# The eight transposes of a quarter, dealt out one by one between its matmuls

**Profile.** How to read it: one execution, slowest core, us unless ns; L and a number is a source line. 1 busy time by engine, 2 the same in 40 slices (tenths; PEclk the granted TensorE clock), 3 DMA queues, 4 the chain that set the end, 5 groups by cost and what they waited for, 6 DMA issues and landing times.

```text
span 1269.1 us, 16306 instructions
## 1 busy us (share of the span) xinstructions
PE 1233.1 (97%) x6080; PEld 1021.1 (80%) x6080; DVE 977.3 (77%) x1262; ACT 890.3 (70%) x1474; POOL 119.2 (9%) x164
## 2 busy tenths in 40 slices
PE   6999999999999999999999999999998999999998
PEld 5888888888888887787787787888887888888886
DVE  7998777787777888997888989574646956449887
ACT  5777777777777888777787787565536745348774
POOL 1010000000000223202112211010101000000000
PEclk9999999999999999999999999999998999999999
DMA  9877778878878977999999998785656868658794
GB/s 290 304 290 287 266 269 292 298 267 299 299 266 314 340 290 277 307 341 319 305 316 310 328 345 324 256 300 198 239 194 229 305 229 297 256 212 326 267 391 170
DMA packets 116655, 362.17 MB, mean 285 GB/s; under 512 B 5728, under 2 KB 12640, under 8 KB 116576
## 3 DMA queue, kind: packets, MB, share of 16 engines
q1 hardware_dynamic: 112352, 359.03, 78.9%
q10 hardware_dynamic: 4224, 2.10, 0.6%
HBM read 291.90 MB, written 69.21 MB: 285 GB/s over the span
## 4 chain that ended last, share of the span: by engine, by line
PE 45%; DVE 8%; ACT 3%; issue 2%; POOL 2%; POOLq 0%; ACTq 0%; DVEq 0%
PE psP L1116 12%; PE psT L1116 8%; PE psQ L1116 6%; PE psP L1118 6%; PE psT L1118 4%; PE psQ L1118 3%; DVE lo L1002 3%; PE psE L1127 1%; DVE lo L1031 1%; ACT acc L544 1%; ACT hi L665 1%; DVE x L790 1%; DVE hj_lo L1002 1%; DVE stats L754 1%; ACT hi L695 1%
## 5 line engine op out<-in xcount | busy, mean ns | idle before, releaser
L1031 DVE TENSOR_TENSOR lo<-raw,hi 128x1024 fp32r<-128x1024 f32 x231 | 276.7, 1221 | 117.4 <-ACT hi L695 116.7
L695 ACT ACTIVATE hi<-raw 128x1024 fp32r<-128x1024 f32 x231 | 240.5, 1057 | 127.9 <-PE psT L1118 75.5
L1116 PE MATMUL psP<-hi,h_hi 128*128 128x512 f32 x614 | 205.3, 415 | 6.9 <-DVE lo L1002 3.6
L878 DVE TENSOR_TENSOR lo<-stage,hi 128x1024 fp32r<-128x1024 f32 x128 | 156.2, 1220 | 70.2 <-ACT hi L592 69.3
L1116 PE MATMUL psP<-lo,h_hi 128*128 128x512 f32 x614 | 190.8, 392 | 0.0
L1118 PE MATMUL psP<-hi,h_lo 128*128 128x512 f32 x614 | 189.5, 390 | 0.0
L818 DVE TENSOR_TENSOR lo<-raw,hi 128x1024 fp32r<-128x1024 f32 x128 | 155.7, 1216 | 5.2 <-ACT hi L558 5.2
L584 ACT ACTIVATE stage<-psT 128x512 f32<-128x512 f32 x256 | 148.8, 587 | 8.9 <-PE psT L1162 8.1
L1162 PE MATMUL psT<-ident,raw 128*128 128x128 f32 x1024 | 134.2, 274 | 12.5 <-DMA raw<-in_adj_dram 12.4
L592 ACT ACTIVATE hi<-stage 128x1024 fp32r<-128x1024 f32 x72 | 76.2, 1058 | 97.5 <-PE psQ L1092 97.3
L1162 PEld LDWEIGHTS psT<-ident,raw 128*128 128x128 f32 x1024 | 119.5, 141 | 29.0 <-issue 13.0
(11 more groups left out here) (194 smaller groups left out, 1855.0 us busy)
## 6 DMA issues: line engine op xcount, KB each, us to landing
raw<-adjT_scratch SPq DMA_DIRECT2D x144, 1024.0 KB, 5.1
raw<-in_adj_dram SPq DMA_DIRECT2D x124, 1024.0 KB, 7.5
adjT_scratch<-stage SPq DMA_DIRECT2D x64, 1024.0 KB, 5.2
keep<-in_adj_dram SPq DMA_DIRECT2D x4, 1024.0 KB, 11.4
keep<-adjT_scratch SPq DMA_DIRECT2D x3, 1024.0 KB, 4.9
out_dram<-x ACTq DMA_DIRECT2D x8, 256.0 KB, 4.5
acc<-adjT_scratch SPq DMA_DIRECT2D x1, 1024.0 KB, 7.2
x<-in_x_dram SPq DMA_DIRECT2D x2, 256.0 KB, 3.2
```

What stands on the lines that cost most here:

```text
L695: act.activation(hi_at(place2(n)), tile2(n), ACT.Copy).then_inc(a_hi, 1)
L878: dve.tensor_tensor(lo_t, t_dst(q), f32(hi_t), ALU.subtract).then_inc(t_lo, 1)
L1031: dve.tensor_tensor(lo_at(place2(n)), tile2(n), f32(hi_at(place2(n))), ALU.subtract).then_inc(a_lo, 1)
L1116: pe.matmul(dst[:, b, :], wh, m[:, half[b]], start=opens, stop=False)
```

**Timings so far.**

| | us |
|---|---|
| time, median of 3 (1271.01 to 1273.23) | 1273.06 |
| the profiled execution, its time | 1270.93 |
| its span | 1269.1 |
| PE busy | 1233.1 |
| PEld busy (weight loads) | 1021.1 |
| DVE busy | 977.3 |
| ACT busy | 890.3 |

**Task.**

```
h = relu(layernorm(x))
x = x + (adj / rowsum(adj)) @ h @ W_in + (adj.T / rowsum(adj.T)) @ h @ W_out
x = x + (adj.T @ relu(layernorm(x))) / colsum(adj)
x = x + concat(h, adj @ h) @ W2            # h = relu(layernorm(x))
x = x + swish(adj @ swish(adj @ h @ W3 + b) @ W3 + b)
```

**Change tried.** The transposes of a quarter are issued one at a time through a function turn(n), called ahead of each of the twelve matmuls of the tile product (n = 0 to 5) and the q product (n = 6 to 11). TURNS names the eight matmuls that a transpose goes ahead of. It holds for the quarters from LAG = 2 to the last of each slab; quarter 1 of a slab keeps its transposes in one block ahead of the tile product, and those of quarter 0 stay at the end of the slab before.

```diff
+    TURNS = (0, 1, 2, 3, 4, 5, 6, 7)
...
+            def product(dst, w_hi, w_lo, m_hi, m_lo, first, last, turn=no_turn, n=0):
+                turn(n)
                 pe.matmul(dst, w_hi, m_hi, start=first, stop=False)
+                turn(n + 1)
                 pe.matmul(dst, w_hi, m_lo, start=False, stop=False)
+                turn(n + 2)
                 return pe.matmul(dst, w_lo, m_hi, start=False, stop=last)
...
+            def both_banks(dst, r, wh, wl, first, last, turn=no_turn):
+                for n, m, opens in ((0, hi_at(r), first), (2, lo_at(r), False)):
                     for b in range(2):
+                        turn(n + b)
                         pe.matmul(dst[:, b, :], wh, m[:, half[b]], start=opens, stop=False)
                 for b in range(2):
+                    turn(4 + b)
                     end = pe.matmul(dst[:, b, :], wl, hi_at(r)[:, half[b]], start=False, stop=last)
...
+            def transpose(J, q, n):
...
+                b, r = n // 4, n % 4
+                if u == 0 and n == 0:
                     pe.wait_ge(*nat_landed(J, q))
                     pe.wait_ge(*nat_landed(J, q + 2))
+                if r == 0 and g > 0:
+                    pe.wait_ge(t_out, 2 * g + b - 1)
+                end = pe.transpose(psT[:, b, r * P:(r + 1) * P],
+                                   nat_tile(4 * I + r, (2 * u + b) * P, P), ident[:, :])
+                if r == 3:
                     end.then_inc(t_done, 1)
...
+                    apart = LAG <= q < SLOTS
+                    def turn(n, J=J, q=q, apart=apart):
+                        if apart and n in TURNS:
+                            transpose(J, q, TURNS.index(n))
                     if q < SLOTS:
-                        if q > 0:
+                        if 0 < q < LAG:
                             transposes(J, q)
                         if first and u == 0:
                             pe.wait_ge(hs_lo, I + 1)
                         pe.wait_ge(nat_lo, g + 1)
                         tile_product(q, q % 2, q == 0, q == SLOTS - 1,
-                                     None if first else J).then_inc(nat_used, 1)
+                                     None if first else J, turn=turn).then_inc(nat_used, 1)
                     if q == SLOTS + LAG - 1 and not last:
                         transposes(J + 1, 0)
                     if q >= LAG:
-                        q_product(J, q - LAG, hj)
+                        q_product(J, q - LAG, hj, turn)
```

More of the change, by code:

```diff
@@ L1088, in _, with no_turn, tile_product @@
         def _(pe):
-            def product(dst, w_hi, w_lo, m_hi, m_lo, first, last):
+            def no_turn(n):
+                pass
+            def product(dst, w_hi, w_lo, m_hi, m_lo, first, last, turn=no_turn, n=0):
+                turn(n)
                 pe.matmul(dst, w_hi, m_hi, start=first, stop=False)
+                turn(n + 1)
                 pe.matmul(dst, w_hi, m_lo, start=False, stop=False)
+                turn(n + 2)
                 return pe.matmul(dst, w_lo, m_hi, start=False, stop=last)
             half = [slice(b * BANK, (b + 1) * BANK) for b in range(2)]
-            def tile_product(k, r, first, last, copied, dst=psP, w_hi=h_hi, w_lo=h_lo):
+            def tile_product(k, r, first, last, copied, dst=psP, w_hi=h_hi, w_lo=h_lo, turn=no_turn):
                 wh, wl = w_hi[:, k * P:(k + 1) * P], w_lo[:, k * P:(k + 1) * P]
@@ L1106, in tile_product @@
                             pe.wait_ge(p_out, 2 * copied - 1 + b)
-                        end = product(dst[:, b, :], wh, wl, r_hi[:, half[b]], r_lo[:, half[b]], first, last)
+                        end = product(dst[:, b, :], wh, wl, r_hi[:, half[b]], r_lo[:, half[b]], first, last, turn, 3 * b)
                         if last and b == 0:
@@ L1110, in tile_product @@
                     return end
-                return both_banks(dst, r, wh, wl, False, False)
-            def both_banks(dst, r, wh, wl, first, last):
-                for m, opens in ((hi_at(r), first), (lo_at(r), False)):
+                return both_banks(dst, r, wh, wl, False, False, turn)
+            def both_banks(dst, r, wh, wl, first, last, turn=no_turn):
+                for n, m, opens in ((0, hi_at(r), first), (2, lo_at(r), False)):
                     for b in range(2):
+                        turn(n + b)
                         pe.matmul(dst[:, b, :], wh, m[:, half[b]], start=opens, stop=False)
                 for b in range(2):
+                    turn(4 + b)
                     end = pe.matmul(dst[:, b, :], wl, hi_at(r)[:, half[b]], start=False, stop=last)
@@ L1130, in _, with q_product @@
             pe.wait_ge(ident_ok, 1)
-            def q_product(J, q, hj):
+            def q_product(J, q, hj, turn=no_turn):
                 I, u = q // 4, q % 4
@@ L1144, in q_product, with transposes @@
                     end = product(psQ[:, I % 2, :], wh, wl, hi[:, 2 + q % 2, bs], lo[:, 2 + q % 2, bs],
-                                  first=(j == 0), last=(j == TS - 1))
+                                  first=(j == 0), last=(j == TS - 1), turn=turn, n=6 + 3 * b)
                 end.then_inc(t_used, 1)
-            def transposes(J, q):
+            def transpose(J, q, n):
                 g = J * SLOTS + q
                 I, u = q // 4, q % 4
-                if u == 0:
+                b, r = n // 4, n % 4
+                if u == 0 and n == 0:
                     pe.wait_ge(*nat_landed(J, q))
                     pe.wait_ge(*nat_landed(J, q + 2))
[L1156 to L1163, removed]
+                if r == 0 and g > 0:
[3 more added lines that the diff above has]
+                if r == 3:
                     end.then_inc(t_done, 1)
+            def transposes(J, q):
+                for n in range(8):
+                    transpose(J, q, n)
             def slab(J, first=False, last=False):
```

**After the run.** Run time went up by 2.2%.

With the transposes dealt out the kernel takes 1299.75 us, the median of four runs (1299.37 to 1304.82), against 1272.46 us for the kernel before beside it (1271.01 to 1273.23). The ratio is 1.0216, with a 95% interval of 1.0195 to 1.0236: 27.3 us slower. The profiled execution took 1304.82 us, span 1301.9 us, about 5 us more than the other three; the later passes are looked at last for that reason.

What follows compares the result with a forecast made beforehand. The prediction took TensorE to bound the first pass, about 20 to 492 us of the profile. It added 30 us for the uncovered waits and 3 us for the fuller slabs to 1273 us, giving 1306 us, range 1282 to 1324.

Steps and rivals of the forecast that it cites:

- the wait moves ahead of the transposes: First pass: PE's wait for the natural tile's split comes about 0.9 us earlier in the quarter, so the split ends too late.
- The size of that term: First pass: 0.3 to 0.4 us lost in three quarters of each four, about 1 us per group, 31 groups: 30 us.
- 3 for the fuller slabs: First and last slabs: a fuller DVE may lose more there, a few us on top, entered as 3 us.
- the 0.2 us that was added to each: At each uncovered wait: a semaphore and a weight load, about 0.2 us together, estimated from the rows' gaps.
- the dealing gains and costs nothing on PE: First pass, PE's own work: each transpose still takes 0.11 us between two products, so 1024 of them gain about zero.
- the block's 0.9 us: First pass, each quarter: eight transposes, from 201.53 to the product behind them, take about 0.9 us, 0.11 us each.
- The way to the faster side: First pass: transposes between long products cost half, 56 us saved against 30 lost, about 1247 us; faster by over 0.2%: 0.12.

**Why the prediction was right.**

The change makes the kernel 27.3 us slower (1272.46 to 1299.75 us) because TensorE now stands at the wait for the split of the natural tile before it has issued any transpose of the quarter. The number that shows it: with the eight transposes kept in one block and only put behind that wait, nothing dealt out, the kernel took 1291.38 us against 1270.87, 20.5 us of the loss. The dealing itself adds about 5 us (in the profiles, 25.7 us lost over the first pass with it, 20.8 with the wait moved alone). The rest, 1.6 us of the 27.3, lies behind the first pass, in untouched code, and is within what single executions differ there.

The prediction was 1306 us, range 1282 to 1324, slower at 0.82. Point by point:

- That the wait moves ahead of the transposes and uncovers the chain q product, hi, transposed lo, natural lo: it holds. In the changed kernel the natural split ends at 205.46 and the waiting weight load starts at 205.51; PE's weight load waited 33.1 us for it in the pass, 2.5 before. With the first four transposes put back ahead of the wait the kernel took 1279.52 us, 8.7 over before.
- The size of that term, 30 us for some 31 groups of four quarters plus 3 for the fuller slabs: this was mis-sized. Three quarters of each four were to lose 0.3 to 0.4 us, about 1 us together. With the wait moved alone four quarters of a middle slab took 14.91 us against 14.52: three of them lost about 0.2, 0.1 and 0.1 us. That is as much as the splits ended behind the start of the transposes in the kernel before (0.19, 0.10 and 0.10 us); the 0.2 us that was added to each for a signal and a weight load was the error. The signal took 0.05 us. The load shows as 0.06 us at most (first transpose to first product 0.85 us behind a wait, 0.79 without), and the chain of the next quarter doesn't wait for it, as it starts at the last product and not at the late transposes. A middle slab so lost 4.1 to 4.3 us where 1 us a group makes 7.5. The first and last slabs, with LayerNorm steps and the update of x in DVE's queue, lost 6.7 and 5.7 us, some 4 us more together than two middle ones, so the 3 us on top were about right. The wait alone is 20.5 us where 33 were forecast.
- That the dealing gains and costs nothing on PE: this step failed, by a small amount. A product and a dealt transpose take 0.346 us where 0.228 + 0.110 was assumed. The prediction also read the block's 0.9 us as the distance to the product behind it; that distance is 0.79 us, and the rest is in the product itself, whose successor starts 0.31 us later and not 0.23. The sum, 0.11 us a transpose, was right. With the natural split cut to 64 columns, so that the wait went from the middle slabs, a quarter took 3.70 us dealt and 3.63 in the block, some 7.5 us over the pass. On top of the wait, which takes in a part of it, the dealing came to about 5 us.
- The way to the faster side, a transpose half hidden between long products for 56 us: none of it is there. The weights of the product behind a transpose start to load when the transpose starts (both at 202.21 us in the trace). That is the likely reason why the 0.11 us stay; no run tests it apart. The Trainium skill's page "TensorE: Matmul & The Clock Gate", section "Architectural detail: the array is 16× 32×32, not 1× 128×128", says that PE's queue can pull a weight load ahead of matmuls in flight. By that rule a transpose might have hidden its neighbour's load; the trace agrees as far as one load beside the running matmul, and shows no second in the quarter from 201.5 to 205.5 us.

So the direction and the mechanism were forecast, but that the total came so close (1306 against 1299.75) is in part luck: the wait came out 12 us smaller than forecast and the dealing 5 us larger, and the two errors have opposite signs. The rival reading, that the transposes finish late in their PSUM buffer (psT) and hold up ACT's copies, has a visible wait for it (75.0 us of ACT idle for psT) but little of the time: with the block behind the wait ACT waited only 13.8 us for psT and the kernel was still 20.5 us slower; with the transposes dealt and the split cut ACT waited 61.8 us for psT and the kernel was only 8.1 us over the kernel before.

**What to carry to other kernels.**

Work that an in-order engine issues ahead of a wait is a cover for whoever produces what it waits for. Before moving or spreading such work, look at when the producer's instruction ends against the new place of the wait, not at the idle time before: here PE had waited 2.5 us in the whole pass, with the natural split ending 0.1 to 0.2 us after the transposes had begun. If it is to be dealt out, keep as much of it ahead of the wait as the producer's chain needs (half was enough in the middle slabs here, where the loss of a slab fell from about 5 to about 1.5 us), and look by themselves at the slabs in which the producer has extra work.

**What the runs showed of the hardware.**

- A 128-column transpose between two 512-column products cost as much here as one in a block, about 0.11 us, and 0.009 us more. Each of these matmuls had weights of its own; nothing of the short one was hidden between the long ones.
- An idle time before a weight load was not the engine's loss: the load idled 0.34 us ahead of a quarter's first transpose, and the distance to that quarter from the one before grew from 3.69 us, the shortest common one, to 3.82 us. The Trainium skill's page "Perfetto Trace Analysis", section "Tensor Engine Instruction (MATMUL, LD_WEIGHTS)", says that the profiler computes a matmul's end and doesn't observe it. The trace fits: a product is recorded at 0.39 us where the next one starts 0.23 us later, and at 0.48 us behind a transpose. That is why distances between starts were used here.
- Two small GpSimd instructions (128x4) took 2.25 and 2.45 us in some places where they took 1.11 and 1.05 us in other executions of the same code. Where they did, TensorE stood about 2.5 us longer at the end of the chain (3.18 against 0.72 us). The later passes of six profiles, in untouched code, differed by up to 9.5 us, most of it by such waits. A difference of a few us between single profiles says little unless the stretches are compared by themselves.
- Between the first pass and the last stretch, TensorE's clock was granted at 1.2 GHz in place of 2.4 eleven times in six profiles, for 3.4 or 6.8 us. Each time that was where it went on after standing for 2.65 to 4.03 us.
